# ELU+1 in a linear-attention block: the copy, the minimum, the exponential and the sum shared out anew over three engines

## The edit

ScalarE copies the bank to xq. GpSimd writes min(x, 0) of two tiles to en. ScalarE takes the exponential of two tiles in one instruction. VectorE computes max(x, 0) + en in one step, the keys (written over xq) in step 1 and the queries (to q_ring) in step 4. The bank is free after ScalarE's copy alone. (Two small buffers also share space with others: kvx lies in kvT_ks, nre in nrm.)

```diff
-            def add_exp_k(H):        # GpSimd, at f == 1
-                    gp.tensor_tensor(kf[:, t, :], kf[:, t, :], er[:, t, D:QK], ALU.add).then_inc(k_s, 1)
-            def add_exp_q(H, b, g):  # GpSimd, at f == 4
-                    gp.tensor_tensor(place, place, er[:, t, 0:D], ALU.add).then_inc(q_s, 1)
+            def negative_part(H, pair):
+                if not (isinstance(H, int) and H == 0):
+                    stand_wait(gp, held, q_s, 2 * H - 1 + pair)
+                    stand_wait(gp, held, k_s, 2 * H - 1 + pair)
+                stand_wait(gp, held, raw_s, TPG * H + 2 * pair + 2)
+                t = slice(2 * pair, 2 * pair + 2)
+                gp.tensor_scalar(en[:, t, :], xq[:, t, :], 0.0, None, ALU.min).then_inc(neg_s, 1)
...
                     fraction(c, f)
-                    if f == 1 and do_kv:
-                        add_exp_k(H - 1)
+                    if f == 0 and do_kv:
+                        negative_part(H - 1, 1)
                     if f > 0:
                         add_bias(c - 1, g, f - 1)
...
-                    if f == 4 and do_kv:
-                        add_exp_q(H - 1, b + LEAD - 1 if g == 0 else b + LEAD, 1 - g)
+                    if f == 7 and do_a:
+                        negative_part(H, 0)
...
-                act.activation(er[:, t, :], Q[t % 2][:, :], ACT.Relu, scale=-1.0).then_inc(relu_s, 1)
+                act.activation(xq[:, t, :], Q[t % 2][:, :], ACT.Copy).then_inc(raw_s, 1)
...
-                for t in (2 * pair, 2 * pair + 1):
-                    act.activation(er[:, t, :], er[:, t, :], ACT.Exp, scale=-1.0).then_inc(exp_s, 1)
+                t = slice(2 * pair, 2 * pair + 2)
+                act.activation(en[:, t, :], en[:, t, :], ACT.Exp).then_inc(exp_s, 1)
...
-            def positive_part(H, t, b, g):   # VectorE, at f == 5, 6, 7 and 0, one tile each
-                dve.tensor_scalar(q_ring[:, b % 2, g * TPG + t, :], Q[t % 2][:, 0:D], 0.0, None,
-                                  ALU.max).then_inc(qpos_s, 1)
-                dve.tensor_scalar(kf[:, t, :], Q[t % 2][:, D:QK], 0.0, None, ALU.max).then_inc(kpos_s, 1)
+            def elu_k(H):
+                for pair in range(2):
+                    t = slice(2 * pair, 2 * pair + 2)
+                    dve.wait_ge(exp_s, 2 * H + pair + 1)
+                    dve.scalar_tensor_tensor(out=xq[:, t, D:QK], in0=xq[:, t, D:QK], scalar=0.0, in1=en[:, t, D:QK],
+                                             op0=ALU.max, op1=ALU.add).then_inc(k_s, 1)
+            def elu_q(H, b, g):
+                    dve.scalar_tensor_tensor(out=place, in0=xq[:, t, 0:D], scalar=0.0, in1=en[:, t, 0:D],
+                                             op0=ALU.max, op1=ALU.add).then_inc(q_s, 1)
...
                     if f == 5 and not (is_last(b) and g == 1):
                         take_constants(bj, gj)
-                    if f == 7 and do_a:
-                        positive_part(H, 2, bh, g)
+                    if f == 1 and do_kv:
+                        elu_k(H - 1)
+                    if f == 4 and do_kv:
+                        elu_q(H - 1, b + LEAD - 1 if g == 0 else b + LEAD, 1 - g)
...
             def qk_bank_free(H, t):
-                pe.wait_ge(kpos_s, TPG * H + t + 1)
+                pe.wait_ge(raw_s, TPG * H + t + 1)
```

More of the change, by code:

```diff
@@ L101, in adaln_block @@
         hT_hi, hT_lo = sb("hT_hi", [P, DC, N], F32R), sb("hT_lo", [P, DC, N], F32R)
-        er = sb("er", [P, TPG, QK])
-        kf = sb("kf", [P, TPG, D])
+        xq = sb("xq", [P, TPG, QK])
+        en = sb("en", [P, TPG, QK])
         VW = P + 2
@@ L107, in adaln_block @@
         kvm = sb("kvm", [P, DC, P])
-        kvx = sb("kvx", [P, DC, P])
         ksr = sb("ksr", [P, DC, P])
         kvT_ks = sb("kvT_ks", [P, 2 * D])
+        kvx = kvT_ks[:, 0:D].rearrange("p (h e) -> p h e", h=DC)
         mg = sb("mg", [P, 2 * D])
@@ L114, in adaln_block @@
         nrm = sb("nrm", [P, TPG * NH])
-        nre = sb("nre", [P, TPG * NH])
         rno = sb("rno", [P, TPG * NH])
@@ L185, in adaln_block @@
         tr_a, hT_hi_s, hT_lo_s = sem("tr_a"), sem("hT_hi_s"), sem("hT_lo_s")
-        qk_mm, v_mm, relu_s, qpos_s, kpos_s, exp_s, q_s, k_s, v_s, kv_mm = (
-            sem(n) for n in ("qk_mm", "v_mm", "relu_s", "qpos_s", "kpos_s", "exp_s", "q_s", "k_s", "v_s", "kv_mm"))
+        qk_mm, v_mm, raw_s, neg_s, exp_s, q_s, k_s, v_s, kv_mm = (
+            sem(n) for n in ("qk_mm", "v_mm", "raw_s", "neg_s", "exp_s", "q_s", "k_s", "v_s", "kv_mm"))
         kv_rd, kv_ev, prep_tr, prep_cp, m_mm, mg_s = (
@@ L380, in rstd_b @@
                 gp.tensor_tensor(rs_b[:, :], ve_b[:, :], expo[:, :], ALU.pow).then_inc(rs_b_s, 1)
-            def add_exp_k(H):
[L384 to L387, removed]
-                    gp.tensor_tensor(kf[:, t, :], kf[:, t, :], er[:, t, D:QK], ALU.add).then_inc(k_s, 1)
-            def add_exp_q(H, b, g):
[L392 to L395, removed]
-                    gp.tensor_tensor(place, place, er[:, t, 0:D], ALU.add).then_inc(q_s, 1)
+            def negative_part(H, pair):
[5 more added lines that the diff above has]
+                gp.tensor_scalar(en[:, t, :], xq[:, t, :], 0.0, None, ALU.min).then_inc(neg_s, 1)
             def q_times_ksum(J, b, g):
@@ L430, in _ @@
             rstd_a(1)
-            add_exp_k(0)
-            add_exp_q(0, 0, 0)
+            negative_part(0, 0)
+            negative_part(0, 1)
             rstd_a(2)
-            add_exp_k(1)
-            add_exp_q(1, 0, 1)
+            negative_part(1, 0)
+            negative_part(1, 1)
             rstd_a(3)
-            add_exp_k(2)
-            add_exp_q(2, 1, 0)
+            negative_part(2, 0)
+            negative_part(2, 1)
             q_times_ksum(1, 0, 1)
             rstd_b(0)
+            negative_part(3, 0)
             q_scale(1, 0, 1)
@@ L499, in hT_high, with copy_qk @@
                                scale=cur_a[:, g, ch:ch + 1]).then_inc(hT_hi_s, 1)
-            def negative_part(H, t):
+            def copy_qk(H, t):
                 act.wait_ge(qk_mm, TPG * H + t + 1)
@@ L505, in negative_part @@
                     act.wait_ge(q_s, 2 * H - 1 + t // 2)
-                    act.wait_ge(k_s, 2 * H - 1 + t // 2)
-                act.activation(er[:, t, :], Q[t % 2][:, :], ACT.Relu, scale=-1.0).then_inc(relu_s, 1)
+                    act.wait_ge(kv_mm, 2 * H - 1 + t // 2)
+                act.activation(xq[:, t, :], Q[t % 2][:, :], ACT.Copy).then_inc(raw_s, 1)
             def exps(H, pair):
-                act.wait_ge(relu_s, TPG * H + 2 * pair + 2)
-                for t in (2 * pair, 2 * pair + 1):
-                    act.activation(er[:, t, :], er[:, t, :], ACT.Exp, scale=-1.0).then_inc(exp_s, 1)
+                act.wait_ge(neg_s, 2 * H + pair + 1)
+                t = slice(2 * pair, 2 * pair + 2)
+                act.activation(en[:, t, :], en[:, t, :], ACT.Exp).then_inc(exp_s, 1)
             def copy_v(H, pair):
@@ L572, in _ @@
             for H in range(AHEAD):
-                negative_part(H, 0)
-                negative_part(H, 1)
+                copy_qk(H, 0)
+                copy_qk(H, 1)
                 copy_v(H, 0)
@@ L586, in _ @@
                     copy_qT(0, 1, U)
-                negative_part(H, 2)
+                copy_qk(H, 2)
                 if H < AHEAD - 1:
-                    negative_part(H, 3)
+                    copy_qk(H, 3)
                     copy_v(H, 1)
@@ L609, in window @@
                     if f == 0 and do_kv:
-                        negative_part(H - 1, 3)
+                        copy_qk(H - 1, 3)
                     if f == 7 and do_a:
-                        negative_part(H, 2)
+                        copy_qk(H, 2)
                     turns(c, G, g, f)
@@ L778, in hT_low @@
                                          op1=ALU.subtract).then_inc(hT_lo_s, 1)
-            def positive_part(H, t, b, g):
-                dve.wait_ge(relu_s, TPG * H + t + 1)
-                if t == 0 and not (isinstance(H, int) and H == 0):
-                    dve.wait_ge(kv_mm, 2 * H)
-                dve.tensor_scalar(q_ring[:, b % 2, g * TPG + t, :], Q[t % 2][:, 0:D], 0.0, None,
-                                  ALU.max).then_inc(qpos_s, 1)
-                dve.tensor_scalar(kf[:, t, :], Q[t % 2][:, D:QK], 0.0, None, ALU.max).then_inc(kpos_s, 1)
+            def elu_k(H):
[5 more added lines that the diff above has]
+            def elu_q(H, b, g):
+                for pair in range(2):
+                    t = slice(2 * pair, 2 * pair + 2)
+                    place = q_ring[:, b % 2, g * TPG + 2 * pair:g * TPG + 2 * pair + 2, :]
+                    stand_wait(dve, held, exp_s, 2 * H + pair + 1)
+                    dve.scalar_tensor_tensor(out=place, in0=xq[:, t, 0:D], scalar=0.0, in1=en[:, t, 0:D],
+                                             op0=ALU.max, op1=ALU.add).then_inc(q_s, 1)
             def read_kv(b):
@@ L820, in normaliser @@
                 dve.wait_ge(n_sum, J + 1)
```

(20 more changed lines are left out.)

## The program it belongs to

```python
h = _layernorm(x) * (1 + ca) + sa
q, k, v = h @ Wq + bq, h @ Wk + bk, h @ Wv + bv          # 16 heads
q, k = elu(q) + 1.0, elu(k) + 1.0
kv = einsum('bhnd,bhne->bhde', k, v);  k_sum = k.sum(axis=2)
out = einsum('bhnd,bhde->bhne', q, kv) / (einsum('bhnd,bhd->bhn', q, k_sum) + EPS)
x = x + ga * (out @ Wo + bo)
h = _layernorm(x) * (1 + cb) + sb
hidden = h @ W1 + b1
act = relu(hidden + quantum_phase * w_imag * sin(theta + hidden * 0.1) * 0.1)
x = x + gb * (act @ W2 + b2)
```

## The kernel as it stood

| | |
|---|---|
| time, median of 3 (lowest to highest) | 858.53 us (858.46 to 861.45) |
| span of the profiled execution | 858.4 us |
| PE busy | 762.5 us (89%) |
| DVE busy | 640.7 us (75%) |
| POOL busy | 557.5 us (65%) |
| ACT busy | 422.1 us (49%) |
| exponentials' input, ACT, L507 | 64 of 599 ns |
| exponentials, ACT, L513 | 64 of 619 ns |
| max(x, 0), DVE, L785 and L787 | 64 of 406 ns and 64 of 411 ns |
| sums, POOL, L388 and L396 | 32 of 1514 ns and 32 of 1335 ns |
| normalise a tile, DVE, L770 and L849 (same operation) | 64 of 752 ns and 64 of 536 ns |

### Profiler output for the unedited kernel

How to read it: one execution, slowest core, us unless ns; L and a number is a source line. 1 busy time by engine, 2 the same in 40 slices (tenths; PEclk the granted TensorE clock), 3 DMA queues, 4 the chain that set the end, 5 groups by cost and what they waited for, 6 DMA issues and landing times. The chain is left out here.

```text
span 858.4 us, 13453 instructions
## 1 busy us (share of the span) xinstructions
PE 762.5 (89%) x4267; PEld 619.7 (72%) x4267; DVE 640.7 (75%) x1231; ACT 422.1 (49%) x682; POOL 557.5 (65%) x579
## 2 busy tenths in 40 slices
PE   6999698999798998989889997989989888888884
PEld 4767476877677876877768776877868777776764
DVE  4846775887969787697969788697868958676653
ACT  1434363656346464645536464454646553444442
POOL 2134365686667786576757776577856866778574
PEclk9989998999999998999999998999999999999999
DMA  4340000000200001000200002000000000000000
GB/s 174 120 150 13 0 1 1 13 26 1 81 7 32 1 15 64 12 25 0 80 0 12 25 0 80 12 25 0 31 0 12 24 1 32 2 24 7 25 26 24
DMA packets 9908, 25.26 MB, mean 29 GB/s; under 512 B 1026, under 2 KB 6222, under 8 KB 8852
## 3 DMA queue, kind: packets, MB, share of 16 engines
q1 hardware_dynamic: 9740, 24.81, 8.0%
q10 hardware_dynamic: 136, 0.05, 0.0%
HBM read 16.38 MB, written 8.48 MB: 29 GB/s over the span
## 5 line engine op out<-in xcount | busy, mean ns | idle before, releaser
L413 POOL TENSOR_TENSOR wk<-wk,nt 128x512 f32<-128x512 f32 x128 | 199.1, 1556 | 167.7 <-DVE nt L865 167.7
L559 ACT ACTIVATE wk<-wk 128x512 f32<-128x512 f32 x128 | 80.8, 631 | 161.7 <-POOL wk L413 161.6
L1025 PE MATMUL Y<-w_hi,a_hi 128*128 128x256 f32 x512 | 150.0, 293 | 6.7 <-DVE a_lo L877 6.7
L877 DVE SCALAR_TENSOR_TENSOR a_lo<-wk,a_hi 128x512 fp32r<-128x512 f32 x128 | 134.2, 1048 | 23.8 <-ACT a_hi L566 21.8
L871 DVE SCALAR_TENSOR_TENSOR wk<-wk,gcoef,U 128x512 f32<-128x512 f32 x128 | 94.2, 736 | 67.1 <-ACT wk L559 66.8
L1026 PE MATMUL Y<-w_lo,a_hi 128*128 128x256 f32 x512 | 143.1, 279 | 0.0
L1027 PE MATMUL Y<-w_hi,a_lo 128*128 128x256 f32 x512 | 142.8, 279 | 0.0
L1025 PE MATMUL U<-h_hi,w_hi 128*128 128x512 f32 x256 | 112.7, 440 | 12.2 <-DVE wk L871 10.1
L553 ACT ACTIVATE wk<-U,cur_f 128x512 f32<-128x512 f32 x128 | 86.9, 679 | 60.9 <-PE U L1027 60.9
L1025 PEld LDWEIGHTS Y<-w_hi,a_hi 128*128 128x128 f32 x512 | 96.9, 189 | 18.0 <-DVE a_lo L877 8.8
L865 DVE TENSOR_SCALAR nt<-wk 128x512 f32<-128x512 f32 x128 | 67.2, 525 | 51.7 <-ACT wk L553 51.6
(11 more groups left out here) (184 smaller groups left out, 1631.4 us busy)
## 6 DMA issues: line engine op xcount, KB each, us to landing
xr<-in_L_attn_x SPq DMA_DIRECT2D x8, 1024.0 KB, 5.2
out<-xr SPq DMA_DIRECT2D x16, 512.0 KB, 2.6
stage<-in_L_ffn_W SPq DMA_DIRECT2D x2, 1024.0 KB, 5.3
q_ring<-in_L_wmod SPq DMA_DIRECT2D x1, 1536.0 KB, 6.2
ga_b<-full_rows SPq DMA_DIRECT2D x8, 128.0 KB, 2.7
bv_b<-full_rows SPq DMA_DIRECT2D x8, 128.0 KB, 3.0
gb_b<-full_rows SPq DMA_DIRECT2D x8, 128.0 KB, 2.9
stage<-in_L_attn_Wq SPq DMA_DIRECT2D x1, 256.0 KB, 9.2
```

What stands on the lines that cost most here:

```text
L413: gp.tensor_tensor(wk[:, f % 4, :], wk[:, f % 4, :], nt[:, f % 2, :], ALU.subtract).then_inc(fr_s, 1)
L559: act.activation(wk[:, f % 4, :], wk[:, f % 4, :], ACT.Sin, scale=SIN_SCALE).then_inc(sn_s, 1)
L877: dve.scalar_tensor_tensor(out=a_lo[:, f % 2, :], in0=wk[:, f % 4, :], scalar=0.0, in1=a_hi[:, f % 2, :].bitcast(F32), op0=ALU.max, op1=AL ...
L1025: pe.matmul(out, a[0], b[0], start=first, stop=False)
```

## A guess before measuring

It took VectorE's queue to bound the windows in steps 0 to 4, with PE waiting on normalised tiles and masked KV. Sum: 858.5 - 4 (step 1) - 6 (step 4) + 1 (minima) = 849 us, 8 in 10 between 836 and 859.

## Timing with the edit

Slower: a run takes 0.81% more time than it did.

The kernel became slower, by under 1%: 865.22 us in the median of seven runs (863.80 to 869.08), against 858.53 us before (856.18 to 861.45, seven runs on the same chip). The ratio is 1.0081, with a 95% interval of 1.0047 to 1.0116. The forecast was 849 us.

The account below looks back on a forecast made before the run.

Parts of the forecast that it names:

- the price of the minimum: GpSimd's two minima of 128x1024: about 1.4 us each, 2.9 us a window, from 0.73 us for a 128x512 tensor_scalar.
- the place: GpSimd's minima in steps 7 and 0 delay the sine chain a little: 13 times 0.1 us, plus 1 us.
- Step 4: VectorE's two maskings beside the query sums fall from 2.54 to 0.8 us; 12 us at most, 6 us counted.
- The gain as a whole: Whole kernel: 858.5 - 4 - 6 + 1 = 849 us; faster by over 0.5% with chance 0.68.
- Step 1: VectorE's normalisations return about 1.5 us, two key steps cost 1.4; gain about 0.3 us in 13 windows, 4 us.
- The prologue: The part before the windows: forecast level, neither gain nor loss.
- The way to slower that was named: Minima ahead of fraction and bias, key steps holding VectorE in step 1: 0.8 us in 13 windows, 869 us; 0.12.

## Review

### Why the prediction was wrong

**The main cause.** The minimum on GpSimd took 2.77 us for 128x1024 (median), twice what was forecast, and stood twice in each window in the queue of the sine chain, the instructions that take each feed-forward block round the engines. With the minima left out and all else of the change kept, the kernel took 821.68 us, 3.9% under the kernel before; with them it took 865.22 us on another chip, 0.8% over the kernel before there.

**The step that failed: the price of the minimum.** The forecast took it from the bias step, a tensor_scalar on the same engine (0.73 us for 512 columns), and came to 1.4 us. The bias step multiplies and adds. In the minimum's place, multiply and add over the same 1024 columns took 1.06 us, the minimum 2.77, multiply and minimum 3.64: the opcode was the same, the arithmetic wasn't. So GpSimd gained nothing (557.5 us busy before, 558.3 after), where 2.65 us a window had been forecast. The Trainium skill, GPSIMD Engine Reference, section 4.1 Engine selection, calls GpSimd roughly at line rate for elementwise add, multiply or max with one input; multiply and add came out at 1.0 ns a column here, which agrees. The minimum, at 2.7 ns a column, did not come near that rate.

**The second miss: the place.** GpSimd takes a fraction from each block, which ScalarE's sine waits for, and adds the bias to the block before it. One minimum stood ahead of the fraction and one between fraction and bias; the forecast counted 0.1 us a window for both. Step 0, the first of the eight steps of a window, grew by 2.4 us in even and 2.1 us in odd windows. With the minimum halved to 1.50 us, about the forecast's own length, step 0 still was 1.15 and 0.8 us above before; with none it was at the length of before. The old sums took 3.0 us of GpSimd in step 1, and taking them out shortened that step by only 0.2 us. Of the 2.8 us of one minimum ahead of a fraction whose input was ready, the fraction waited 2.6 and the step grew by 2.1 to 2.4.

**Step 4, right in kind, too small in size.** VectorE's two maskings took 2.54 us beside GpSimd's query sums and were forecast at 0.8 us without them; they took 0.50. TensorE's next projection so began 2.1 us sooner in the even windows (every other window, the only ones with this masking), where 1.7 had been forecast and then halved, as a next wait would take some back. But step 5 of the even windows fell by 3.1 us, from 10.34 to 7.27. The rest goes with the clock, for which the forecast had no term: behind its wait for the masked KV TensorE's granted clock had been at half (1.2 GHz) for 2.5 to 6.8 us of each such step before, and in step 5 after it was full. The new query steps stand ahead of VectorE's sine step; what they take back was not tried.

**The gain as a whole was under-sized too.** With the minima left out, the rest of the change made the kernel 34 us faster (855.62 to 821.68 us), where the terms of the forecast add up to 10. Beside step 5, step 2 gained 0.5 us, which had no term, and the granted clock rose from 0.964 to 0.989 in the mean; its share of the 34 us was not separated.

**Step 1, near by luck.** A gain of 0.3 us was forecast, 0.2 us came. But 1.5 us given back less 1.4 us for the key steps is 0.1 and not 0.3, and less came back: in the windows a normalisation went from 0.87 to 0.72 us and not to 0.54, which gives back 0.6 us in four. With the minima left out it took 0.45. VectorE's four key and query steps took about what they were priced at, 0.69 and 0.76 us in the mean against 0.68.

**The prologue, forecast level.** It grew by 3.1 us; without the minima it shrank by 3.1. There each group passes through copy, minimum, exponential and join; that little else hides them is a reading of the order and was not tried by itself, and the granted clock differs there too.

**The way to slower that was named** had the right mechanism: minima ahead of fraction and bias. Its other half, VectorE held by the second exponential in step 1, didn't come about: from 140 to 760 us VectorE has no wait for an exponential. At 0.8 us a window it was too small for step 0, and with the gain of step 4 left out its 869 us came near for the wrong sum. That its chance was only 0.12 goes back to the same low price of the minima.

### What to carry to other kernels

Price an instruction by the same arithmetic on the same engine: a row with the same opcode and another operation was off by two to three times here. Work on an engine that is idle a third of the time is not free; look at which instruction stands behind it in that engine's queue, and whether its input is already there. And when an engine's work leaves a step, look for what ran beside it: here two small VectorE instructions fell from 2.54 to 0.50 us. Count a wait of TensorE with what follows it: here the step behind the wait had run in part at half the clock, and without the wait it did not.

### What the runs showed that was not expected

- GpSimd's tensor_scalar over 128x1024 float32 took 1.06 us as multiply and add, 2.77 us as minimum and 3.64 us as multiply and minimum (medians of 32). The added multiply alone cost 0.86 us. Why the minimum is slow was not tried.
- The time follows that one instruction ever more steeply. Per us added to each of 32 minima it rises by about 0.9% of the kernel's time up to 1.06 us, 2.2% from 1.50 to 2.77 us and 4.3% from 2.77 to 3.64 us (ratios to the kernel before, over the differences in length). The first of these is within the noise of the ratios. That a short instruction hides in part in GpSimd's idle time, and a long one pushes the chain whole, would explain it and was not shown.
- VectorE's 128x128 masking took 0.29 us alone and 1.28 us beside GpSimd's sums, 4.4 times as long.
- In the kernel before, TensorE's granted clock fell to half in step 5 of each of the seven even windows from 0 to 12; in the kernel with the minima left out it did so in one of them.
